# Three passes of an edge scatter-sum: more sums in flight, and every row tile gathered by GpSimd

### What is the reference?

```python
def _wgc_layer(h, W, rel_w, heads, rels, tails):           # layer 0, three times
    msg = rel_w[rels][:, None] * h[tails]
    agg = jax.ops.segment_sum(msg, heads, num_segments=N_ENT) + h
    return jnp.tanh(agg @ W)
...
x_nei = x @ w_nei_W.T                                       # layer 2, a mean over edges
msg = x_nei[src] + edge_attr @ w_edge_W.T
out = jax.ops.segment_sum(msg, dst, num_segments=n)
...
m_data = Xs @ W_data.T + b_data                             # layer 3, two edge types
m_ctrl = Xs @ W_control.T + b_control
msg = jnp.where((edge_types == 0)[:, None], m_data, m_ctrl)
agg = jax.ops.segment_sum(msg, dst, num_segments=X.shape[0])
```

### What was edited?

The second and third pass by source keep 16 one-hots and 16 sums in flight, and VectorE adds 15 tiles behind its one-hots. The typed pass keeps 32 of each, at a lag of 28, and its ring of gathered tiles grows from 64 slots (and 4 for fetched tiles) to 128, laid over two buffers that now lie side by side. The mean pass keeps 12 and 8. No tile is fetched row by row any more: GpSimd gathers all of them, and the tables of row addresses, their stores and their loads are gone. In the typed pass TensorE waits for landed tiles by groups of eight, and VectorE waits for the table's last store before it makes its first one-hot.

```diff
-BANKS, ADD_LAG = (0, 1, 2, 3, 6, 7), 8
+BANKS = (0, 1, 2, 3, 6, 7)
+SUM_DEPTH, SUM_LAG = 16, 15
+MEAN_DEPTH, MEAN_LAG = 12, 8
+TYPED_DEPTH, TYPED_LAG = 32, 28
+TYPED_SLOTS = 128
...
-FETCH_EVERY = 80
...
-        HN = sb("HN", [128, NT, 144])
         RA = sb("RA", [128, 6528])
         RB = sb("RB", [128, NW * 292])
         RC = sb("RC", [128, 6528])
-        ARENA = sb("ARENA", [128, 34 * 145 + 5 * NTB * 128])
+        ARENA_N = 34 * 145 + 5 * NTB * 128
+        POOLED = sb("POOLED", [128, ARENA_N + NT * 144])
+        ARENA = POOLED[:, 0:ARENA_N]
+        HN = POOLED[:, ARENA_N:ARENA_N + NT * 144].rearrange("p (a b) -> p a b", b=144)
...
-        FROW = [GR[:, 4608:4736], RC[:, 0:128], GR[:, 4736:4864], RC[:, 128:256]]
-        FROW_MEAN = [RC[:, 2816:2944], RC[:, 2944:3072]]
-        GT = ARENA[:, 0:73 * 128].rearrange("p (a d) -> p a d", d=128)
+        GT = POOLED[:, 0:TYPED_SLOTS * 128].rearrange("p (a d) -> p a d", d=128)
...
-        OHW12 = RB[:, 0:12 * WN].rearrange("p (a b) -> p a b", b=WN)
+        OHW16 = RB[:, 0:SUM_DEPTH * WN].rearrange("p (a b) -> p a b", b=WN)
+        OHT32 = RC[:, 768:768 + TYPED_DEPTH * WD].rearrange("p (a b) -> p a b", b=WD)
...
+            elif k == TYPED:
+                o = t // 8
+                e.wait_ge(s_ring[o % 12], 16 * (seen[k][o % 12] + sum(min(8, NTT - 8 * i) for i in range(o % 12, o + 1, 12))))
...
-        FE = FETCH_EVERY
-        SP_TILES, ACT_TILES, SP_TYPED, ACT_MEAN, ACT_TYPED = (range(FE - 3, NT0, FE), range(FE - 1, NT0, FE), range(FE - 3, NTT, FE), range(FE - 1, NTL, FE),
-                                                              range(FE - 1, NTT, FE))
-        FETCH = {SUM0 + 1: (SP_TILES, ACT_TILES), SUM0 + 2: (SP_TILES, ACT_TILES), MEAN: (range(0), ACT_MEAN), TYPED: (SP_TYPED, ACT_TYPED)}
...
-        def slot_of(t):
-
-            for e, tiles in enumerate(FETCH[TYPED]):
-                if t in tiles:
-                    return 64 + 2 * e + tiles.index(t) % 2
-            return t % 64
...
-        def fetch(e, k, tiles, table):
-
-            regs, flat = [], table.rearrange("n d -> (n d)").bitcast(U8)
-            for i, t in enumerate(tiles):
-                s, _, place = fetched(k, t)
-                row, col = divmod(place_row(k, t), NTB)
-                if i >= 2:
-                    t2 = tiles[i - 2] if k < TYPED else last_step(tiles[i - 2])
-                    e.wait_ge(s_mm, fours_before[k] + t2 // 4 + 1)
-                for r in range(128):
-                    if r % 16 == 0:
-                        for g in regs:
-                            e.free_register(g)
-                        regs[:] = [e.alloc_register(f"f{k}_{t}_{r + j}") for j in range(16)]
-                        e.load(regs, WTAB[1 + row:2 + row, col * 128 + r:col * 128 + r + 16], bass_reorder=False)
-                    b = e.snap(regs[r % 16], donate=True, min_val=0, max_val=512 * (table.shape[0] - 1))
-                    e.dma_start(place[r:r + 1, :].bitcast(U8), flat[bass.ds(b, 512)].rearrange("(a b) -> a b", a=1)).then_inc(s, 16)
...
-        def one_hot(t, wide):
-
-            if wide:
-                return OHW12[:, t % 12, :]
+        def one_hot(i, t):
+
+            if i in (SUM0 + 1, SUM0 + 2):
+                return OHW16[:, t % SUM_DEPTH, :]
+            if i == TYPED:
+                return OHT32[:, t % TYPED_DEPTH, :]
             return OHN8[:, t % 12, :] if t % 12 < 8 else OHN4[:, t % 12 - 8, :]
 
         def first_one_hot(t):
 
             return RB[:, t % 24 * WN:t % 24 * WN + WN]
 
-        def sums_of(t, wide):
-
-            if wide:
+        def sums_of(i, t):
+
+            if i == SUM0:
                 return PS[BANKS[t % 12 // 2]][:, t % 2 * WN:t % 2 * WN + WN]
+            if i in (SUM0 + 1, SUM0 + 2):
+                return PS[t % SUM_DEPTH // 2][:, t % 2 * WN:t % 2 * WN + WN]
+            if i == TYPED:
+                return PS[t % TYPED_DEPTH // 4][:, t % 4 * WD:t % 4 * WD + WD]
             return PS[BANKS[t % 12 // 4]][:, t % 4 * WD:t % 4 * WD + WD]
+
+        def lag_of(i):
+            return {MEAN: MEAN_LAG, TYPED: TYPED_LAG}.get(i, SUM_LAG)
...
-                n, base, base4 = ROW_PASSES[i], before[i], fours_before[i]
+                n, base, base4, lag = ROW_PASSES[i], before[i], fours_before[i], lag_of(i)
                 width, blocks = (WN, NW) if weighted else (WD, ND)
-                for t in range(n + ADD_LAG):
+                for t in range(n + lag):
                     if t < n:
                         if own_terms:
                             own_term(t)
-                        if t > ADD_LAG:
-                            v.wait_ge(s_ad, base + t - ADD_LAG)
+                        if t > lag:
+                            v.wait_ge(s_ad, base + t - lag)
...
-                    if t >= ADD_LAG:
-                        k = t - ADD_LAG
+                    if t >= lag:
+                        k = t - lag
                         w = window(v, regs, tab, k, blocks)
...
-                        v.tensor_tensor(sl, sl, sums_of(k, weighted), ALU.add).then_inc(s_ad, 1)
+                        v.tensor_tensor(sl, sl, sums_of(i, k), ALU.add).then_inc(s_ad, 1)
...
+            v.wait_ge(s_tabm[0], 16 * 4)
+            v.wait_ge(s_tabm[1], 16 * 3)
...
-                            t_.wait_ge(s_ad, before[i] + t - 8)
-                        if t < ROW_TILES[i]:
+                            t_.wait_ge(s_ad, before[i] + t - TYPED_LAG)
+                        if t < ROW_TILES[i] and (i != TYPED or t % 8 == 0):
...
-                    if t in fetched_in(i):
-                        s_fetched, count, rows = fetched(i, t)
-                        t_.wait_ge(s_fetched, count)
-                    ramp = first_one_hot(t) if i == SUM0 else one_hot(t, wide)
+                    ramp = first_one_hot(t) if i == SUM0 else one_hot(i, t)
                     if i == TYPED:
-                        w = window(t_, slots, SLOTTAB, t, 68)
+                        w = window(t_, slots, SLOTTAB, t, TYPED_SLOTS)
                         if t >= 784:
                             ramp = LAST_OH[:, t - 784, :]
-                        m = t_.matmul(sums_of(t, wide), ramp, GT[:, bass.ds(w, 1), :].rearrange("p a b -> p (a b)"), start=True, stop=True)
+                        m = t_.matmul(sums_of(i, t), ramp, GT[:, bass.ds(w, 1), :].rearrange("p a b -> p (a b)"), start=True, stop=True)
                     else:
-                        m = t_.matmul(sums_of(t, wide), rows, ramp, start=True, stop=True)
+                        m = t_.matmul(sums_of(i, t), rows, ramp, start=True, stop=True)
...
-                if layer < 2:
-                    a_.wait_ge(s_pld, 80)
-                    a_.wait_ge(s_tab, TAB_PUT[f"h{layer + 1}"])
-                    fetch(a_, SUM0 + layer + 1, ACT_TILES, TAB[layer + 1])
...
-                    if i == TYPED and t >= 48 and t % 4 == 0:
-                        p.wait_ge(s_mm, base4 + (last_step(t + 3 - 64) if t >= 64 else t - 48) // 4 + 1)
+                    if i == TYPED and t >= 80 and t % 4 == 0:
+                        p.wait_ge(s_mm, base4 + (last_step(t + 3 - TYPED_SLOTS) if t >= TYPED_SLOTS else t - 80) // 4 + 1)
...
-                    place = GT[:, slot_of(t), :] if i == TYPED else GD[:, t % SLOTS, :]
-                    if t not in fetched_in(i):
-                        p.indirect_dma_start(place, None, table, bass.IndirectOffsetOnAxis(ap=idx[:, t:t + 1], axis=0)
-                                             ).then_inc(s_ring[t // 4 % 12], 16)
+                    place = GT[:, t % TYPED_SLOTS, :] if i == TYPED else GD[:, t % SLOTS, :]
+                    p.indirect_dma_start(place, None, table, bass.IndirectOffsetOnAxis(ap=idx[:, t:t + 1], axis=0)
+                                         ).then_inc(s_ring[(t // 8 if i == TYPED else t // 4) % 12], 16)
...
-                s_.wait_ge(s_pld, 80)
-                s_.wait_ge(s_tab, TAB_PUT[f"h{layer + 1}"])
-                fetch(s_, SUM0 + layer + 1, SP_TILES, TAB[layer + 1])
```

More of the change, by code:

```diff
@@ L139, in program @@
         KRD = dram("KRD", (NTB * 128, 128), BF16)
-        PLD = dram("PLD", (NTB * 12, 128), I32)
         (iW1, iW2, iW3, iEN, iRE, iGW, iSS, iNE, iED, iDA, iCO, iSE) = range(12)
@@ L203, in program @@
         s_out_t, s_out_v, s_out = sem("out_t"), sem("out_v"), sem("out_put")
-        s_pld = sem("row_places")
         def edges(ap):
@@ L242, in program @@
         RL, RLF = RC[:, 6272:6400].bitcast(I32), RC[:, 6400:6528]
-        HNF = HN[:, :, :].rearrange("p a b -> p (a b)")
+        HNF = POOLED[:, ARENA_N:ARENA_N + NT * 144]
         DSTR, SRCR, TYR, WINR, KEYR = (by_tile(RC, 1792 + 896 * k) for k in range(5))
@@ L264, in program @@
         GD = GR[:, 0:SLOTS * 128].rearrange("p (a d) -> p a d", d=128)
-        FROW = [GR[:, 4608:4736], RC[:, 0:128], GR[:, 4736:4864], RC[:, 128:256]]
-        FROW_MEAN = [RC[:, 2816:2944], RC[:, 2944:3072]]
-        GT = ARENA[:, 0:73 * 128].rearrange("p (a d) -> p a d", d=128)
```

(80 more changed lines are left out.)

### Where does the old version spend its time?

One profiled execution on the slowest core, in us unless ns is written; L12 is line 12 of the kernel. 1 busy time (PEld: TensorE's weight loads), 2 busy tenths in 40 slices (PEclk: granted clock), 3 DMA queues, 4 the chain that ended last, 5 costly groups with the idle time before them and its releaser, 6 DMA issues. The chain is left out here.

```text
span 9643.7 us, 103197 instructions
## 1 busy us (share of the span) xinstructions
PE 4811.4 (50%) x18494; PEld 3700.9 (38%) x18494; DVE 5168.3 (54%) x18154; ACT 1742.1 (18%) x5242; POOL 5806.8 (60%) x6089
## 2 busy tenths in 40 slices
PE   2333359544444444445555546767645555633223
PEld 2233247433333233333333335555445545532223
DVE  5645459555544455455767766666644444443333
ACT  3222237200000000003455433333300000100000
POOL 5666679665555565554666646666456666256555
PEclk8666579776777667666676665555567777755555
DMA  3322235211112111111111122222133333211111
GB/s 87 70 67 70 68 89 142 75 44 43 43 42 50 42 43 43 42 41 49 47 47 47 47 58 70 70 70 72 53 85 89 90 89 91 62 42 44 40 41 49
DMA packets 509932, 591.27 MB, mean 61 GB/s; under 512 B 134139, under 2 KB 402275, under 8 KB 509268
## 3 DMA queue, kind: packets, MB, share of 16 engines
q0 software_dynamic: 181216, 378.30, 14.1%
q1 hardware_dynamic: 315066, 202.79, 7.4%
q10 hardware_dynamic: 13002, 3.54, 0.2%
HBM read 496.25 MB, written 88.30 MB: 61 GB/s over the span
## 5 line engine op out<-in xcount | busy, mean ns | idle before, releaser
L2238 POOL DMA_INDIRECT ARENA<-TAB,ARENA x1572 | 1492.6, 949 | 1088.8 <-issue 434.5
L1658 PE MATMUL PS<-RB,ARENA 128*128 128x256 f32 x4796 | 1471.8, 469 | 1317.0 <-issue 1014.0
L1658 PEld LDWEIGHTS PS<-RB,ARENA 128*128 128x128 f32 x4796 | 1092.9, 237 | 1693.0 <-issue 1190.2
L995 DVE TENSOR_TENSOR RA<-RA,PS 128x256 f32 x1612 | 666.8, 414 | 1223.7 <-remote 751.1
L2238 POOL DMA_INDIRECT ARENA<-TABN,IDX x820 | 777.1, 948 | 554.8 <-issue 218.7
L2238 POOL DMA_INDIRECT ARENA<-TABM,RC x764 | 724.0, 948 | 634.5 <-issue 212.6
L2217 POOL DMA_INDIRECT ROWD<-RB,ARENA x830 | 831.6, 1002 | 439.6 <-issue 256.1
L2251 POOL DMA_INDIRECT ARENA<-TABQ,ARENA x806 | 762.4, 946 | 486.9 <-issue 226.6
L995 DVE TENSOR_TENSOR RB<-RB,PS 128x128 f32 x1660 | 468.1, 282 | 745.6 <-remote 495.1
L978 DVE TENSOR_SCALAR RB<-IOTA,ARENA 128x256 f32<-128x256 f32 x1612 | 713.1, 443 | 101.2 <-ACT RA L1986 43.4
L2260 POOL DMA_INDIRECT ARENA<-TABG,IDX x560 | 544.4, 972 | 340.8 <-issue 150.0
(11 more groups left out here) (449 smaller groups left out, 10564.2 us busy)
## 6 DMA issues: line engine op xcount, KB each, us to landing
RC<-in_edge_attr_dram SPq DMA_DIRECT2D x830, 64.0 KB
ARENA<-ROWD SPq DMA_DIRECT2D x201, 264.0 KB
RB<-KRD SPq DMA_DIRECT2D x52, 512.0 KB
RA<-KRD SPq DMA_DIRECT2D x52, 512.0 KB
ARENA<-TAB,ARENA POOLq DMA_INDIRECT x1572
ARENA<-TAB SPq DMA_DIRECT2D x1280, 0.5 KB
ARENA<-TAB ACTq DMA_DIRECT2D x1280, 0.5 KB
RC<-TAB ACTq DMA_DIRECT2D x1280, 0.5 KB
```

Of the source, the lines that this page charges most:

```text
L995: v.tensor_tensor(sl, sl, sums_of(k, weighted), ALU.add).then_inc(s_ad, 1)
L1658: m = t_.matmul(sums_of(t, wide), rows, ramp, start=True, stop=True)
L2238: p.indirect_dma_start(place, None, table, bass.IndirectOffsetOnAxis(ap=idx[:, t:t + 1], axis=0)).then_inc(s_ring[t // 4 % 12], 16)
```

### What were the times without the change?

| | |
|---|---|
| timed, median of 3 runs | 8033.09 us (8032.04 to 8039.93) |
| profiled execution, span | 9643.7 us |
| GpSimd (POOL) busy | 5806.8 us, 60% |
| VectorE (DVE) busy | 5168.3 us, 54% |
| TensorE (PE) busy | 4811.4 us, 50%, mean granted clock 0.661 |
| ScalarE (ACT) busy | 1742.1 us, 18% |
| second and third pass by source | about 1790 to 4340 us of the span |
| mean pass; typed pass | about 7016 to 8240 us; 8335 to 9610 us |

### Faster or slower?

Run time went up by 0.65%.

The changed kernel takes 8089.95 us (median of 4, 8083.09 to 8095.35), the kernel before 8035.76 us on the same chip: a ratio of 1.0065, 95% interval 1.005 to 1.0079. It is slower by 0.65%, where 7,740 us had been forecast.

The account below looks back on a forecast made before the run. GpSimd should bound the passes but was held up by late fetched tiles and register loads; removing both gives some 640 us of 9,643.7, counted a bit under half, about 290 us off: 7,740 us, 8 in 10 between 7,440 and 7,980.

Parts of the forecast that it names:

- GpSimd should set the pace and doesn't: Source passes: 806 gathers by GpSimd need about 1,010 us, the pass takes 1,250 us; the rest is lost downstream.
- the whole sum: All passes together: gains of some 640 us of the profiled 9,643.7 us, of which about 290 us were counted.
- the 200 us forecast for each pass: Each source pass: would fall from 1,250 to about 1,050 us in the trace's time.
- The length forecast for a source pass after the change: Source pass with deeper queues and 20 more gathers: about 1,050 us in the trace's time.
- a bit under half: Share of the some 640 us expected in a timed run, since waiting may be the profile's own: about 290 us.
- TensorE stands some 20 us for a fetched tile: Source pass: TensorE waits some 20 us per row-wise fetched tile, four times per queue in 1,000 us; GpSimd then waits 134.9 us.
- VectorE stands still for window registers, up to 7.7 us: Source pass: VectorE stops about once in 16 tiles for register loads; with lag 8 TensorE soon has no one-hots.
- some 290 us of such loads: Source pass: VectorE's window register loads, added to 613.54 us of work, stay under GpSimd's 1,010 us.
- 255 us less forecast: Typed pass: would fall from 1,275 to about 1,020 us, with fetched-tile waits of 171.9 us and VectorE's loads of 433.1 us.
- The cost per gather: Added gathers, 20 in each source pass and the typed pass, 10 in the mean pass: 1.25 us each.
- contrary case: Without profiler GpSimd already sets the pace: 70 more gathers cost 88 us, deeper buffers return nothing, 8,120 us; slower: 0.12.

### Why was the prediction wrong?

**The main cause.** In a timed execution GpSimd already set the pace of these passes, one gather in 1.25 us (0.944 us and 0.3 us of issue), and the change gave it 68 gathers more, for tiles that the queues of SyncE and ScalarE had brought in time. Leaving just those 68 gathers out saved 81.5 us with shallow queues (12 sums in flight) and 84 us with deep ones (16 and 32). Against that the change returned some 17 us for the tables of row addresses and 12 to 15 us by the depth of the typed pass. 82 - 17 - 12 = 53 us, and 54 were measured (8089.95 against 8035.76); the two traces differ by 58.3 us.

**"GpSimd should set the pace and doesn't" failed, and with it the whole sum.** It was read from a trace of 9643.7 us, while the kernel took 8033.09 us when timed. In that trace a source pass took 1,250 us. In a second trace of the same kernel, 8035.1 us long, two source passes took 1999.1 us, a thousand each: the 200 us forecast for each pass were never there to be won. The length forecast for a source pass after the change, about 1,050 us, was right (1,030 us), because GpSimd's pace was; the length before it was not. The forecast noted the gap of 1,610 us and kept "a bit under half" of the gains; the right share was almost none. A warning stood in the trace itself: its waits "remote" hit VectorE, GpSimd and ScalarE alike, in stages that the change doesn't touch as well. At one place of the third source pass GpSimd and VectorE stand still together:

```profile
3475.98 0.42 DVE L995 TENSOR_TENSOR RA<-RA,PS 128x256 f32 x1 [7.61 <-remote]
3476.11 0.95 POOL L2238 DMA_INDIRECT ARENA<-TAB,ARENA  x1 [2.86 <-remote]
```

In the second trace no wait at all is put down to "remote".

**"TensorE stands some 20 us for a fetched tile" was right of the long trace and wrong of timed runs.** A tile was due from each queue every 100 us. In the 9643.7 us trace SyncE's queue took 120 to 126 us to issue the 128 row DMAs of most tiles and never waited for a buffer in the source passes, so tiles came late and this queue, not GpSimd, set the pace: ten tiles at 125 us are the 1,250 us of a pass. In the 8035.1 us trace it took 51 us and then waited for its buffer, 8 times in 980 us, 39 us on average; TensorE waited for no fetched tile in the source passes and once, 2.2 us, in the typed pass. With these tiles neither fetched nor gathered the kernel took 8029.4 us, 16.8 us less than with its fetches, and that is the address tables: in the kernel before, their store was waited for on the queue that next had to store the node table, which held that queue for 1609.18 - 1592.35 = 16.8 us ahead of the second source pass. The forecast had left this gain out.

**"VectorE stands still for window registers, up to 7.7 us" named the wrong cause.** The register load itself has a median of 1.1 us in both traces of the kernel before. The waits of up to 7.7 us are put down to "remote" and are gone from the second trace, where VectorE's waits at its sums that nothing else explains are 0.9 us at most. So the "some 290 us of such loads" were not loads: some 50 loads of 1.1 us make 55 us a pass. The load in the 9643.7 us trace:

```profile
L477 DVEq TENSOR_LOAD <-WTAB x411: 1094/1099/3155, 1361.6 to 9620.8; - x137
```

Sixteen tiles of VectorE's work need 16 x (0.45 + 0.41) = 13.8 us and one such load 1.1, against 20 us of GpSimd's, so it keeps up. Whether a lag of 8 covers a load was tested: with fetches kept and 16 sums in flight in the source passes alone the kernel took 1.0002 times as long (0.9992 to 1.0012).

**The typed pass: 255 us less forecast, 3.6 us more measured.** From first to last gather it took 972.4 us before and 976.0 us after. That depth helps here was right in kind, but it is worth 15 us: with all tiles gathered the pass takes 991.2 us with 12 sums and 64 slots, 976.0 us with 32 and 128. What the depth removes are two waits of GpSimd, 8.84 and 7.76 us, within the first 100 us of the pass.

**The cost per gather was right.** The forecast had 1.25 us for each; 1.20 to 1.23 was measured, for 68 gathers and not the 70 of its sum. Its contrary case, in which GpSimd already sets the pace and the added gathers cost 88 us (8,120 us), was the one that came; the forecast gave 0.12 to a slower kernel. Even that case missed the 12 to 15 us that the depth returned and the 17 us of the tables: the kernel with all tiles gathered, no address tables and shallow queues took 8110.91 us, the full change 8089.95.

The Trainium skill, Perfetto Trace Analysis, section DMA Optimizations, says that balancing DMAs across the engines that can issue them may help where descriptor generation is the bottleneck. The runs agree: 68 tiles on the queues of SyncE and ScalarE were worth 81.5 us of GpSimd's time for 16.8 us of preparation. The Trainium skill, Perfetto Trace Analysis, section DMA Instruction — SWDGE (GPSIMD), says that a DMA issued by GpSimd ends in the profile when its descriptors are made, not when the data is there. The trace of 8035.1 us agrees. Semaphores count groups of four tiles, and in the second source pass the fourth gather starts at 1625.36 us and ends 0.95 us later; TensorE, which waits for the rows, starts at 1628.50, 2.2 us after that end:

```profile
1625.36 0.95 POOL L2238 DMA_INDIRECT ARENA<-TAB,ARENA  x1 [0.30 <-issue]
...
1628.50 3.49 PE L1658 MATMUL PS<-RB,ARENA 128*128 128x256 f32 x8 [18.08 <-DMA ARENA<-TAB,ARENA]
```

**What stays open.** What held up the first profiled execution, and with it the issuing of the row DMAs, wasn't found: the kernel's instructions were the same 103,197 in both. The Trainium skill, NOTIFIC — the notification-queue block, section 7.1, describes a queue of notification records that in one of its settings stalls its producer when full; no run here shows whether that happened. Open too is whether the move of two buffers costs a few microseconds: the stretch between the source passes and the mean pass took 2302 us in the two kernels with the move and 2293 to 2300.5 in the others.

### What carries over to other kernels?

Compare the span of a profiled execution with the timed median before you read a wait from it. Where they differ by a fifth, as here, discount all waits that several engines share, look how long the queues took to issue (here over twice as long as in the second trace), and take the pace of each engine from what is not disturbed (a gather took 0.947 and 0.944 us in the two traces, and the issue behind it 0.3 us in both). The gathers of the 9643.7 us trace would have raised the doubt:

```profile
L2238 POOL DMA_INDIRECT ARENA<-TAB,ARENA x1572: 942/947/1102, 1797.4 to 4332.2; - x197
L2238 POOL DMA_INDIRECT ARENA<-TABN,IDX x820: 942/947/1013, 7016.6 to 8237.3; - x164
L2238 POOL DMA_INDIRECT ARENA<-TABM,RC x764: 942/947/1001, 8335.5 to 9595.8; - x191
```

From first to last they take 5,016 us, and 3,156 gathers at 1.25 us make 3,945. The 1,070 us above GpSimd's pace are less than the 1,610 us by which the timed kernel was quicker, so in a timed run there might be nothing above it. That doesn't prove that GpSimd is the limit, but it is a reason to profile again before forecasting.

In these passes, where GpSimd's issue rate was the bound, deeper queues behind it returned only its waits for buffers (15 us), and work taken off it counted in full (81.5 us for 68 gathers). A small store that a queue waited for ahead of a large one delayed the gathers that needed the large one, by 16.8 us.

### What did the runs show of the hardware?

- Two profiled executions of one kernel lasted 9643.7 and 8035.1 us. Busy times hardly differ (GpSimd 5806.8 and 5801.7 us, VectorE 5168.3 and 5197.3); waits grew, and so did the time in which SyncE's queue issued 128 row DMAs with their register loads, from 51 us to between 120 and 126 for most tiles, which isn't counted as busy.
- Fetches of single rows, 128 for each of 68 tiles, did not visibly slow the gathers beside them: the two source passes took 1999.1 and 2002.7 us in two kernels with them, and 2001.4 and 1999.4 us in two kernels without them and with the same gathers.
- Storing a 14 KB table transposed and waiting for it held SyncE's queue for 16.5 us in the 8035.1 us trace of the kernel before (1592.35 to 1608.86 us):

```profile
1592.35 0.36 SPq L2329 DMA_DIRECT2D PLD<-AD  x1
1608.86 0.27 SPq L2334 DMA_DIRECT2D WTAB<-PLD  x1
```
